# Inverse roots of the first eight tiles by Newton steps on VectorE, in a cross-attention and expert-FFN kernel

## What was changed

The square root of tiles 0 to 7 leaves ScalarE. VectorE computes 1/sqrt(variance + eps) for these eight tiles by itself, from a first guess by integer operations on the bits and three Newton steps, when tile 7 has its statistics, before it takes projection 8. It normalises tiles 0 to 3 before it takes projection 9 and tiles 4 to 7 before projection 10. The remaining two square roots of this layernorm stay on ScalarE. `newton` is a new buffer of 4 x 8 values on each partition.

```diff
...
+    NEWTON = 3
+    FIRST_TILES = (NC - 2) * TQ
...
+        newton = sb("newton", [P, 4, FIRST_TILES])
...
             CLOSE += [("project", t - 1, 0)] if t > TAIL0 else []
 
 
-        ROOT_AT = NC * SLOTS - 3
-
         def taken_before_close(k):
 
             return sum(x[0] != "turn" for x in CLOSE[:k])
...
                 c, g = divmod(s // KT, NG)
                 kt = s % KT
                 rows = P if kt < KT - 1 else KLAST
-                if s == ROOT_AT:
-                    root(0, FIRST_ROOT)
                 if kt == LAG and s >= KT:
                     take_att(*divmod(s // KT - 1, NG))
 
...
                 if c >= 0 and r == FLAT_AT:
                     flat(c)
 
-            def normalise(t0, t1):
-
-                link(dve.reciprocal(rstd[:, t0:t1], sd[:, t0:t1]))
-                for t in range(t0, t1):
+            def inverse_root(t0, t1):
+
+                n = t1 - t0
+                a, h, y, z = (newton[:, i, 0:n] for i in range(4))
+                bits = [x.bitcast(i32) for x in (a, y)]
+                link(dve.tensor_scalar(a, mv[:, t0:t1, 1], EPS, 1.0, ALU.add, ALU.mult))
+                link(dve.tensor_scalar(bits[1], bits[0], 1, None, ALU.logical_shift_right))
+                link(dve.tensor_scalar(bits[1], bits[1], -1, 0x5F3759DF, ALU.mult, ALU.add))
+                link(dve.tensor_scalar(h, a, -0.5, 0.0, ALU.mult, ALU.add))
+                for i in range(NEWTON):
+                    out = y if i < NEWTON - 1 else rstd[:, t0:t1]
+                    link(dve.tensor_tensor(z, y, y, ALU.mult))
+                    link(dve.tensor_tensor(z, z, h, ALU.mult))
+                    link(dve.scalar_tensor_tensor(out, z, 1.5, y, ALU.add, ALU.mult))
+
+            def normal(tiles):
+
+                for t in tiles:
                     dve.tensor_scalar(xn2[:, t, :], xs[:, t, :], mv[:, t, 0:1], rstd[:, t:t + 1],
                                       ALU.subtract, ALU.mult).then_inc(xn2_s, 1)
+
+            def normalise(t0, t1):
+
+                link(dve.reciprocal(rstd[:, t0:t1], sd[:, t0:t1]))
+                normal(range(t0, t1))
 
             def turned_bank(n, b):
                 return NE - 1 + b if n == NC - 1 else b if n == 1 else M_BANK + CLOSE.index(("turn", n, b)) % 4
...
                 share(n)
 
             for k, (kind, n, b) in enumerate(CLOSE):
-                if (kind, n, b) == ("turn", 0, 0):
+                if (kind, n) == ("project", FIRST_ROOT):
                     for g in range(NG):
 
                         dve.wait_ge(q_s[g], NC * 32)
-                    dve.wait_ge(sqrt_s, 3)
-                    normalise(0, FIRST_ROOT)
+                    dve.wait_ge(stats_s, TT + FIRST_ROOT)
+                    inverse_root(0, FIRST_ROOT)
+                if kind == "project" and FIRST_ROOT < n <= FIRST_ROOT + NC - 2:
+                    normal(range((n - FIRST_ROOT - 1) * TQ, (n - FIRST_ROOT) * TQ))
                 if (kind, n) == ("spread_tile", TAIL0):
                     turned(1)
                     dve.wait_ge(den_turn_s, 1)
                     dve.reciprocal(rec_t[:, :, :], ps[:, V_BANK, 0:TQ * H].rearrange("p (t h) -> p t h", t=TQ)
                                    ).then_inc(rec_s, 1)
-                    dve.wait_ge(sqrt_s, 4)
+                    dve.wait_ge(sqrt_s, 3)
                     link(dve.reciprocal(rstd[:, FIRST_ROOT:TAIL0], sd[:, FIRST_ROOT:TAIL0]))
                     dve.tensor_tensor(off_t[:, :], mv[:, FIRST_ROOT:TAIL0, 0], rstd[:, FIRST_ROOT:TAIL0],
                                       ALU.mult).then_inc(off_s, 1)
...
                     link(dve.bn_stats(st[:, n, :], xs[:, n, :]))
                     dve.bn_aggr(mv[:, n, :], st[:, n, :]).then_inc(stats_s, 1)
 
-            dve.wait_ge(sqrt_s, 5)
+            dve.wait_ge(sqrt_s, 4)
             normalise(TAIL0, TT)
             share(NC - 2)
             share(NC - 1)
```

More of the change, by code:

```diff
@@ L46, in cross_attention_then_expert_ffn @@
     u32 = mybir.dt.uint32
+    i32 = mybir.dt.int32
     ALU = mybir.AluOpType
@@ L985, in _ @@
                     flat(c)
+            def inverse_root(t0, t1):
[13 more added lines that the diff above has]
+                for t in tiles:
+                    dve.tensor_scalar(xn2[:, t, :], xs[:, t, :], mv[:, t, 0:1], rstd[:, t:t + 1],
+                                      ALU.subtract, ALU.mult).then_inc(xn2_s, 1)
             def normalise(t0, t1):
                 link(dve.reciprocal(rstd[:, t0:t1], sd[:, t0:t1]))
-                for t in range(t0, t1):
-                    dve.tensor_scalar(xn2[:, t, :], xs[:, t, :], mv[:, t, 0:1], rstd[:, t:t + 1],
-                                      ALU.subtract, ALU.mult).then_inc(xn2_s, 1)
+                normal(range(t0, t1))
             def turned_bank(n, b):
```

## What the kernel has to compute

```python
def layernorm(x, eps=1e-05):
    m = mean(x, axis=-1); v = var(x, axis=-1)
    return (x - m) / sqrt(v + eps)

def xattn(x, ctx):          # x: 2048 x 256, ctx: 1601 x 256, 16 heads of 16
    q, k, v = x @ wq + bq, ctx @ wk + bk, ctx @ wv + bv
    p = softmax(q @ k.T / 4)            # of each head
    return (p @ v) @ wo + bo

def ffn(x):                 # one of 8 experts for the whole sequence
    e = argmax(mean(x, axis=tokens) @ Wr + br)
    return relu(x @ W1[e] + b1[e]) @ W2[e] + b2[e]

x = x + xattn(layernorm(x), ctx)
return x + ffn(layernorm(x))            # the change is in this layernorm
```

## Where the time went without the edit

| what | us |
| --- | --- |
| median of 3 runs (lowest, highest) | 757.66 (756.89, 759.18) |
| profiled execution: its time, its span | 758.89, 756.8 |
| TensorE busy (share of the span) | 739.0 (98%) |
| VectorE busy | 591.2 (78%) |
| ScalarE busy | 538.0 (71%) |
| GpSimd busy | 83.6 (11%) |
| chain that ended last: TensorE, VectorE, ScalarE | 93%, 3%, 1% of the span |
| VectorE idle before the adds of the last four projections among attention | 2.13, 0.96, 5.08, 1.49 |

### One profiled run, no edit

The page is one execution under the profiler, slowest core; times in us unless marked ns, Lnnn a source line. Parts: engine busy times, 40 slices in busy tenths (PEclk is TensorE's granted clock), DMA queues, the critical chain, the costliest instruction groups (busy, mean ns, idle before and its releaser), DMA issues.

```text
span 756.8 us, 14867 instructions
## 1 busy us (share of the span) xinstructions
PE 739.0 (98%) x6074; PEld 397.1 (52%) x6074; DVE 591.2 (78%) x789; ACT 538.0 (71%) x1000; POOL 83.6 (11%) x111
## 2 busy tenths in 40 slices
PE   5999999999999999999999999999999998999998
PEld 4754444444444444444444444444444444779988
DVE  2758889999999999999999999999997136754341
ACT  3612278888898888988888888888889865383450
POOL 5421214100000021000002100000210000062000
PEclk9999999999999999999999999999999999999999
DMA  9888780000101010010101001010100000030011
GB/s 234 212 164 227 192 299 10 23 23 8 31 2 32 22 40 23 8 31 2 32 23 39 25 6 31 2 32 2 39 6 4 10 1 9 14 105 1 29 36 49
DMA packets 23907, 39.30 MB, mean 52 GB/s; under 512 B 4731, under 2 KB 13764, under 8 KB 23840
## 3 DMA queue, kind: packets, MB, share of 16 engines
q1 hardware_dynamic: 21022, 33.97, 17.0%
q0 software_dynamic: 1792, 4.18, 1.9%
q10 hardware_dynamic: 1026, 0.21, 0.2%
HBM read 22.27 MB, written 13.50 MB: 47 GB/s over the span
## 4 chain that ended last, share of the span: by engine, by line
PE 93%; DVE 3%; DMA 2%; ACT 1%; issue 0%; SPq 0%; DVEq 0%; ACTq 0%
PE ps L1231 29%; PE ps L1211 22%; PE ps L1193 17%; PE ps L1303 3%; PE ps L1168 2%; PE ps L1268 2%; PE ps L1422 2%; PE ps L1420 2%; PE ps L1421 2%; PE ps L1400 2%; PE ps L1401 2%; PE ps L1405 2%; PE ps L1151 2%; PE ps L1157 1%; PE ps L1127 1%; DVE part_max L953 1%
## 5 line engine op out<-in xcount | busy, mean ns | idle before, releaser
L953 DVE TENSOR_REDUCE part_max<-ps 128x2 f32<-128x804 f32 x512 | 482.9, 990 | 38.2 <-PE ps L1193 30.5
L806 ACT ACTIVATE r_p<-ps 128x512 f32<-128x512 f32 (+1 forms) x832 | 441.7, 596 | 83.7 <-PE ps L1211 66.5
L1231 PE MATMUL ps<-r_p,v_all 128*32 128x256 f32 (+2 forms) x3200 | 252.8, 399 | 0.7 <-ACT r_c L786 0.3
L1211 PE MATMUL ps<-r_kq 50*128 50x512 f32 (+1 forms) x832 | 229.0, 458 | 1.7 <-ACT r_p L806 1.6
L1193 PE MATMUL ps<-r_kq 48*128 48x402 f32 x1024 | 217.9, 397 | 0.8 <-DVE part_max L953 0.8
L1211 PEld LDWEIGHTS ps<-r_kq 50*128 50x128 f32 (+1 forms) x832 | 107.4, 180 | 118.9 <-ACT r_p L806 91.2
L1193 PEld LDWEIGHTS ps<-r_kq 48*128 48x128 f32 x1024 | 99.5, 184 | 81.8 <-issue 44.7
L1231 PEld LDWEIGHTS ps<-r_p,v_all 128*32 128x32 f32 (+1 forms) x3200 | 68.0, 108 | 102.1 <-issue 66.0
L1095 DVE TENSOR_TENSOR hid<-r_c,hid 128x512 fp32r<-128x512 f32 x32 | 24.7, 780 | 35.9 <-ACT hid L852 35.7
L865 ACT ACTIVATE r_c<-ps,b_sb 128x512 f32<-128x512 f32 x32 | 21.9, 687 | 27.2 <-PE ps L1405 24.6
L1422 PE MATMUL ps<-w_high,hid 128*128 128x256 f32 x128 | 36.0, 281 | 0.0
(11 more groups left out here) (117 smaller groups left out, 467.2 us busy)
## 6 DMA issues: line engine op xcount, KB each, us to landing
r_kq<-q_terms SPq DMA_DIRECT2D x32, 192.0 KB, 3.6
r_kq<-k_terms SPq DMA_DIRECT2D x8, 600.4 KB
q_terms<-q_part SPq DMA_DIRECT2D x8, 512.0 KB, 4.5
k_terms<-k_part SPq DMA_DIRECT2D x4, 800.5 KB, 11.0
xs<-in_x SPq DMA_DIRECT2D x4, 512.0 KB, 12.0
q_terms<-q_part SPq DMA_DIRECT2D x8, 256.0 KB, 4.6
xs<-in_x POOLq DMA_DIRECT2D x1, 2048.0 KB, 12.2
out_x<-xs SPq DMA_DIRECT2D x16, 128.0 KB, 1.7
```

The lines of the kernel that those rows point to most:

```text
L806: act.activation(probs[0:rows, s % PR, j, :], ps[0:rows, e % NE, :], ACT.Exp, scale=SCALE).then_inc(prob_s, 1)
L953: dve.reduce_max(part_max[:, unit % 2, :, j, t, quarter], ps[:, bank:bank + 2, 0:MW], AX.X).then_inc(max_s, 1)
L1211: pe.matmul(ps[0:rows, e % NE, :], kpack[half, pair, kt * P:kt * P + rows], qbuf[half, pair, :], start=True, stop=True).then_inc(score_s, 1)
L1231: last = pe.matmul(ps[j * COL:(j + 1) * COL, V_BANK, cols], v, probs[0:rows, s % PR, j, cols], start=(kt == 0), stop=(kt == KT - 1 and par ...
```

## On the chip

The kernel now needs 0.66% less time.

The kernel after the change takes 753.6 us (median of 9 runs, 752.97 to 756.58). The kernel before took 759.18 us in the 9 runs beside it (756.89 to 762.68), with the three shown earlier among them. The ratio is 0.9934 with a 95% interval of 0.9917 to 0.9951, which is 5.0 us less, between 3.7 and 6.3; the two medians by themselves lie 5.6 us apart. The profiled execution has a span of 751.6 us against 756.8.

What follows compares the result with a forecast made beforehand. The prediction took TensorE to bound the kernel where the change acts. Idle time 1.64, clock fall 1.7 and wait before the first turn 0.81 sum to 4.1 us gained, giving 753.6 us, range 752.2 to 756.0.

Steps and rivals of the forecast that it cites:

- The idle time goes: Last group of attention: TensorE's 1.64 us of idle time, while ScalarE loads tables around its square root, disappears.
- The clock's fall goes with it: Right behind that idle time: granted clock of 0.62 over 4.5 us, costing 1.7 us of work, goes too.
- The wait before the first turn goes: After the last projection: TensorE's 0.81 us wait for the first four normalised tiles before turning them goes.
- The Newton steps are free: VectorE around the last four projections: 13 added operations, 3.1 us, fit in idle times before the adds.
- Behind the turns nothing moves: Behind TensorE's turns: VectorE's second copy waits for the second turn, so its chain shifts by what TensorE gains.
- The rival: Behind the last exponentials the clock falls anyway, Newton steps delay the last adds; about 761 us, chance of slower 0.03.
- The total: Whole kernel: a gain of 4.1 us, to 753.6 us.

## Looking back

### Why the prediction was right

The main cause of the gain is that ScalarE no longer changes its tables between its last exponentials. Before the change, 1.28 us of table load, 0.30 us of square root and another 1.28 us of table load stood there, and TensorE, which may run only three score products ahead, was idle for 1.64 us and then, in the profiled execution, ran at half its clock for a time. With the square root alone put back into the changed kernel (its result unused), the stretch from projection 8 to the widening of the last reciprocals took 22.58 us instead of 19.14: 3.44 of the 4.24 us that the change wins in this stretch. With an operation of the same size that needs no table load in the place of the square root, the stretch took 19.13 us.

**The idle time goes: right, a little small.** The prediction priced the wait of TensorE for the table loads at 1.64 us, the idle time of the row. With the table loads kept and the wait filled with seven unused products, so that the clock stayed up, the stretch was 1.99 us longer than after the change; 0.11 us of that is the filling that ran long. That leaves 1.88 us. Most of the 0.24 us over 1.64 is that the two score products which the wait separates take 0.43 + 0.43 us apart (with the wait filled, from their starts to the next starts), and 0.67 us when they follow each other (after the change, starts at 623.80 and 624.47). Here the idle time in the row was less than what the wait cost.

**The clock's fall goes with it: right, and shown to be caused by the idle time.** The prediction expected 1.7 us from this, by a granted clock of 0.62 over 4.5 us, between 1.0 (2.4 GHz) and 0.5 (1.2 GHz). Filling the wait alone kept the clock at 1.00 and shortened the stretch by 1.45 us, about 1.56 with the filling's own 0.11. Below 1.000 in their mean clock were nine of ten executions with the table loads alone, none of ten with the wait filled as well, and none of nine after the change. What the prediction did not see is that the fall is not in every execution of the kernel before: 15 of 21 lie below 1.000, and the 6 at 1.000 took at most 757.60 us, the others at least 757.83. What decides between them no run shows. The Trainium skill, "TensorE: Matmul & The Clock Gate", Part 1, says that this clock gate has only these two levels and that it goes by how busy TensorE has been of late. The trace agrees with the two levels, with windows of 1.00, 0.50 for 2 us, and 1.00 again, and the pair of kernels with and without filling agrees with the second point.

**The wait before the first turn goes: right in sum, made of two parts.** The prediction had 0.81 us for TensorE's wait for the normalised tiles; from projection 11 to the first turn the change won 4.06 - 3.19 = 0.87 us. Normalising between the projections is little more than half of it: with all eight normalisings put back behind the last statistics, this part grew by 3.69 - 3.19 = 0.50 us, and the whole stretch by 0.44. The other 0.37 us had come almost all from what stood between the last statistics and the first normalising, the semaphore of ScalarE's root (a root that was done 8.8 us earlier) and the reciprocal: 0.45 us from start to start before, 0.10 with the normalisings late.

**The Newton steps are free: right, though they do not fit before the first add.** The 13 steps on VectorE were priced at 3.1 us and took 2.63, 0.20 us each. That is more than the 2.13 us of idle time before the add of projection 8. They and the normalisings fill idle times before the adds of projections 8 to 10. They delay the add of projection 8 by 0.62 us, whose bank TensorE needs only four entries of its list CLOSE later; TensorE shows no idle time between projection 8 and the second turn.

**Behind the turns nothing moves: right.** From the second turn to the widening it takes 6.98 us before and 6.99 after, since VectorE's copy is still released by TensorE's turn. The rival, a clock that falls all the same somewhere behind, did not come: behind the turn every window of 10 us is at 1.00, and no execution after the change has a mean clock below 1.000.

**The total is right, though the exact agreement is partly luck.** The sum was 4.1 us and the stretch gave 4.24. It was taken from 757.66 us, the median of three runs; over nine runs the kernel before has 759.18, and the measured gain is 5.0 us, with 3.7 to 6.3 as its interval. The sum is inside, but the same sum taken from 759.18 would have given 755.1 us. The median of the kernel before moves with the share of executions in which the clock falls: of the 21, those below 1.000 have a median of 758.63 us and those at 1.000 one of 755.75. These 2.9 us are more than the 1.56 us of one fall; the rest stays open. Of the 5.2 us between the two profiled spans, 0.58 lie ahead of projection 8 and 0.38 behind the widening, and neither can be put down to the change: in the six profiled kernels the first unused products after the loading stage start anywhere from 40.06 to 42.32 us, and from there to projection 8 it is 579.4 to 579.6 us in all six. The 0.38 is mostly the landing of the expert's weights, 3.92 us on the chain of work that ended last before and 3.55 after; in the four experiments it is 3.41 to 3.76.

**What the table loads cost.** The Trainium skill, "ScalarE: Activation LUTs", section "What ACT_TABLE_LOAD costs", gives about 1283 ns for a load and 1380 ns for a drain, 2.66 us for every switch. This case's trace agrees on the load (1.28 us) and shows no such drain: in the kernel before, the load at 622.96 us began 0.02 us after the exponentials before it ended, and the next exponentials began 0.02 us after the second load had ended. These are the exponentials on both sides:

```profile
621.86 1.08 ACT L806 ACTIVATE r_p<-ps 128x512 f32<-128x512 f32 x2 [1.09 <-PE ps L1211]
...
625.87 2.06 ACT L806 ACTIVATE r_p<-ps 128x512 f32<-128x512 f32 x4
```

Two switches with the root between them took 625.87 - 622.94 = 2.93 us. An estimate from the page's figure would be 5.3 us for the two switches; here the trace decides.

### What to carry to other kernels

One tiny activation from another table in a stream that TensorE depends on costs two table loads, and if the wait reaches TensorE, the clock's fall behind it may come too: here 8 values on each partition cost 3.4 us in the profiled executions, nearly half of that through the clock. Look at the granted clock behind every idle time of TensorE before you price its removal, and if the wait must stay, try unused products in it: seven of them kept the clock at 1.00 here. Look at the mean clock of every execution too, as a fall that comes only in some of them moves the median. A square root that is wanted early can be 13 small VectorE steps, when VectorE has idle time in that stage; beside table loads that stayed, the same steps won only 0.80 us of the stretch.

### What the runs showed of the hardware that was not expected

The low clock came back alike when its cause was put back: 0.62 over 4.50 us before, 0.62 over 4.55 us with the root put back. It does not start with the idle time, and not at its end either. In the kernel before, the windows of half a microsecond have 1.00 in the idle time and in the first half microsecond of work, from 626.50 us; then 0.91, and 0.50 from 627.50 us, a microsecond after the work began again.

The fall does not come in every execution. In the kernel before it is missing in 6 of 21, and with the root put back in one of ten.

The shorter idle times brought no fall in the profiled executions: the clock stayed at 1.00 over the windows that hold the 0.81 us before the first turn in the kernel before, and the 0.43 us there with the normalisings late. In this order:

```profile
634.30:637.20 2.90, 2.09 (x22) 1.13 (x18) 2.60 (x8) 1.47 (x3) 0.00 (x0) 1.00 0.01 3
...
631.20:634.30 3.10, 2.67 (x28) 1.13 (x24) 3.07 (x11) 2.05 (x5) 0.00 (x0) 1.00 0.00 0
```

With the normalisings late, one of the six executions has a mean clock of 0.998 all the same, and it is the longest of them, 757.63 us. It was not profiled, so where its clock fell is not known, and a short idle time is not shown to be harmless in every execution.
